# Moving the placing and step planning of a second edge list to between two graph walks, and clearing the sums in one piece

**Profile.** How to read it: one execution, slowest core, us unless ns; L and a number is a source line. 1 busy time by engine, 2 the same in 40 slices (tenths; PEclk the granted TensorE clock), 3 DMA queues, 4 the chain that set the end, 5 groups by cost and what they waited for, 6 DMA issues and landing times. The chain is left out here.

```text
span 5013.7 us, 71099 instructions
## 1 busy us (share of the span) xinstructions
PE 2613.9 (52%) x11994; PEld 1967.2 (39%) x11996; DVE 3117.7 (62%) x11046; ACT 800.1 (16%) x2548; POOL 3125.6 (62%) x3214
## 2 busy tenths in 40 slices
PE   5500265666655554555555555001379999999300
PEld 4300144444434343333333333001257777777200
DVE  8899477777776666888888555653533333333354
ACT  2100011111111110000000000000234444444100
POOL 1131677777765776777777777445467777777722
PEclk9755578777777777777877777555579999999655
DMA  3000344344433444444443444212112222222134
GB/s 99 27 3 6 69 103 105 104 104 105 102 84 80 107 106 85 106 106 103 105 101 99 109 109 105 58 56 60 34 31 38 35 37 36 37 35 37 23 113 150
DMA packets 302918, 377.84 MB, mean 75 GB/s; under 512 B 181383, under 2 KB 214024, under 8 KB 302788
## 3 DMA queue, kind: packets, MB, share of 16 engines
q0 software_dynamic: 136432, 298.94, 26.1%
q1 hardware_dynamic: 144752, 44.72, 3.9%
q10 hardware_dynamic: 21604, 32.98, 1.8%
HBM read 318.88 MB, written 57.65 MB: 75 GB/s over the span
## 5 line engine op out<-in xcount | busy, mean ns | idle before, releaser
L558 POOL DMA_INDIRECT ring<-table,idx x2736 | 2639.9, 965 | 943.3 <-issue 813.7
L908 PE MATMUL bank<-prod,ident 128*128 128x260 f32 x3712 | 1320.0, 517 | 1136.7 <-DVE prod L1486 1133.7
L908 PEld LDWEIGHTS bank<-prod,ident 128*128 128x128 f32 x3712 | 906.3, 256 | 1489.0 <-issue 1317.0
L1463 DVE TENSOR_TENSOR zbuf<-ring,er 128x16 f32<-128x16 f32 x684 | 121.2, 177 | 1143.1 <-DMA ring<-table,idx 759.4
L1486 DVE TENSOR_TENSOR prod<-ring,bank 128x1040 f32<-128x1040 f32 x464 | 571.3, 1231 | 2.5 <-issue 0.4
L1037 PE MATMUL bank<-region 128*128 128x256 f32 x1600 | 436.7, 420 | 73.8 <-ACT region L784 73.8
L670 ACT ACTIVATE bank<-escore 128x20 f32<-128x20 f32 x464 | 88.5, 191 | 2020.0 <-DVE escore L1476 2011.8
L1037 PEld LDWEIGHTS bank<-region 128*128 128x128 f32 x1600 | 313.3, 206 | 169.7 <-ACT region L784 91.1
L1028 PE MATMUL bank<-big,region 128*128 (+1 forms) x3200 | 376.5, 279 | 5.0 <-DVE row_f L1629 5.0
L1028 PEld LDWEIGHTS bank<-big,region 128*128 128x128 f32 x3200 | 367.0, 194 | 22.9 <-issue 22.9
L886 PE MATMUL bank<-ident,region 128*50 128x128 f32 x2 | 0.8, 410 | 488.2 <-DVEq L1278 488.2
(11 more groups left out here) (338 smaller groups left out, 3708.6 us busy)
## 6 DMA issues: line engine op xcount, KB each, us to landing
ring<-table,idx POOLq DMA_INDIRECT x2736
expert_outputs<-region ACTq DMA_DIRECT2D x100, 256.0 KB
region<-expert_outputs SPq DMA_DIRECT2D x50, 512.0 KB, 4.2
idx<-gnn_slots SPq DMA_DIRECT2D x472, 2.0 KB
table<-row ACTq DMA_DIRECT2D x50, 132.0 KB
big<-in_x SPq DMA_DIRECT2D x5, 1280.0 KB, 11.4
region<-in_L_ffn_W SPq DMA_DIRECT2D x2, 2048.0 KB, 12.3
place<-gnn_steps SPq DMA_DIRECT2D x240, 0.0 KB
```

The costliest lines, as they stand in the source:

```text
L558: pool.indirect_dma_start(tile, None, tab, bass.IndirectOffsetOnAxis(ap=index.bitcast(U32), axis=0)).then_inc(sem, 16)
L908: m = pe.matmul(bank[s % 2][:, 0:w], ident[:, :], prod[s % 2][:, r, :], start=(r == 0), stop=(r == ROUNDS - 1))
L1463: m = mine.put(V.tensor_tensor(zbuf[:, :, :], rg[s][:, :, w:w + 4], er[:, hc].unsqueeze(1).to_broadcast([P, ROUNDS, HEADS]), ALU.add))
```

**Starting point.**

| What | us |
|---|---|
| time, median of 3 runs (5012.39 to 5016.23) | 5015.53 |
| profiled execution, own time | 5015.53 |
| its span | 5013.7 |
| GpSimd busy over the span | 3125.6 (62%) |
| VectorE busy over the span | 3117.7 (62%) |
| TensorE busy over the span | 2613.9 (52%) |
| GpSimd idle before ring gathers, 500 to 1425 us, issue | 176.4 |
| the same, put down to VectorE's product | 29.6 |
| clear of `big1` (128x13260 f32) at the start, on GpSimd | 11.242 |
| a clear of 128x400 int32 on VectorE | 0.392 |

**Computes.**

```python
def reference(x, src, dst, ...):
    # _L0_gnn_ref: two layers of
    #   feat = h @ W; e = leaky(el[src] + er[dst]); softmax over the edges of each dst
    #   rst = segment_sum(alpha * feat[src], dst); elu(rst + b)      6250 nodes, 106250 edges
    x = x + _L0_gnn_ref(_layernorm(x, axis=-1), src, dst, ...)
    # _L0_ffn_ref: the same attention with 4 heads x 4 over 131072 + loop edges gives scores,
    #   top 2 of 4 experts, out = sum_e gate_e * (gelu(x @ W1[e] + b1[e]) @ W2[e] + b2[e])
    x = x + _L0_ffn_ref(_layernorm(x, axis=-1)[None], ..., L0_ffn_edge_index)[0]
    return x
```

**Modification.**

`placed`/`places` of the `ffn` list leave the middle of `gnn1`, and `steps` leaves its place behind `fin2`; both now stand between `gnn1` and `gnn2` on VectorE and TensorE. SyncE writes the steps before the second walk instead of behind the sorted list. The turn no longer clears its tile's total; one memset of all of `big1` between the walks does.

```diff
--- before.py
+++ after.py
@@ -515,9 +515,9 @@
             slots_out("gnn")
             lists_in("ffn")
             walk("gnn1")
+            steps_out("ffn")
             walk("gnn2")
             sorted_out("ffn")
-            steps_out("ffn")
             slots_out("ffn")
             sp.wait_ge(S("list_listed"), list_base("ffn", "listed") + 1)
             sp.dma_start(w1_sb, t["L0_ffn_W1"].rearrange("e (k p) f -> p e k f", p=P)).then_inc(S("experts_in"), 16)
@@ -938,7 +938,6 @@
                     hist_edge(False).then_inc(S("list_hist_done"), 1)
                     starts("ffn")
                     ranks("ffn")
-                    places("ffn")
                     with pe.Fori(0, n - HIST_BODIES) as k:
                         for s in range(STEPS):
                             step(k + HIST_BODIES, s)
@@ -1014,8 +1013,9 @@
             ranks("gnn")
             steps("gnn")
             walk("gnn1")
+            places("ffn")
+            steps("ffn")
             walk("gnn2")
-            steps("ffn")
             project("projf", lambda h: wgat[:, h, :], 16 + 8)
             pe.wait_ge(S("experts_in"), 32)
             pe.wait_ge(S("expert_in_kept"), TILES)
@@ -1429,7 +1429,6 @@
                     if s == 2:
                         hold(dve, S("slot_out"), k * 16 + 16)
                         mine.put(V.tensor_copy(gi[0][:, :], home[:, at(1)]))
-                        mine.put(V.tensor_copy(sums[:, at(w)], zero_b[:, 0:1].to_broadcast([P, w])))
                         dve.wait_ge(S("slot_xn"), k + 1)
                         mine(V.tensor_copy(big2[:, at(DIM)], slot_x))
                     if s == 3:
@@ -1542,7 +1541,7 @@
                     if L == "gnn1":
                         slot(*place_of(steps - 1), finished[(steps - 1) // STEPS], mine)
 
-                per = (7 if on_pe else 9) * STEPS + (8 if L == "gnn1" else 0)
+                per = (7 if on_pe else 9) * STEPS + (7 if L == "gnn1" else 0)
                 at = 0
                 if L == "gnn1":
 
@@ -1557,7 +1556,6 @@
                         mine.leave(HIST_TURNS)
                     starts("ffn")
                     ranks("ffn")
-                    placed("ffn")
                     at = HIST_BODIES
                 if L == "gnn2":
 
@@ -1776,7 +1774,10 @@
             lists("ffn")
             walk("gnn1")
             dve.sem_inc(S("gnn1_walked"), 1)
+            placed("ffn")
+            line(V.memset(big1[:, :], 0.0))
             line(V.memset(top[:, :], NONE))
+            steps("ffn")
             walk("gnn2")
             first_gather("fin2", "gnn")
             with dve.Fori(0, PAIRS) as k:
```

**Effect.** New time over old: 1.0059, so slower.

The kernel after takes 5043.98 us (median of 4, 5041.63 to 5048.9) against 5015.47 us: ratio 1.0059, 95% interval 1.0042 to 1.0077, so 28.5 us slower. Its profiled execution took 5050.7 us, with a span of 5048.9 us; the last 6 us of its 35 us over the span before arose behind the ffn projection, in the last walk and the output loop, and are not explained here.

What follows compares the result with a forecast made beforehand. GpSimd's gathers were taken to pace the first walk, with all work between the walks on the path. 62.3 us in, less 27.2 for the placing and 3 for small clears, gave +32 us: 5048 us, range 5036 to 5058.

Steps and rivals of the forecast that it cites:

- Where the change acts: First walk: GpSimd sets the pace, standing 54.95 us for VectorE's list work; between the walks everything added is on the path.
- The placing, 27.2 us out and 27.2 in: Mid first walk, 27.2 us come back in full; between the walks the same 27.2 us are added.
- The large clear: Between the walks: clearing 13260 columns adds an estimated 11.1 us, all on the path.
- The steps, 21.0 us and 3 us for SyncE's write: Between the walks: second list's steps add 21.0 us, SyncE's write and its landing about 3 us more.
- The steps save nothing where they left: At their old place: no saving, since they ran beside GpSimd's 50 source gathers, which take 62 us.
- The small clears, 3 us: First walk: 59 copies, 18 us busy, mostly hidden behind gathers; removing them gives 3 us.

**Why the prediction of 5048 us, slower, was right.**

The main cause of the outcome: the planning steps of the second list left a place where they were hidden behind GpSimd's gathers and came between the two walks, where the whole next stage waits for VectorE. With the steps alone put back the kernel was as fast as the kernel before (ratio 0.9993, interval 0.9984 to 1.0003, against 1.0059 with the full change), and the second walk's first gather came 29 us earlier after the first walk. The clear of all sums costs 14 us there, and the removed small clears give 7 to 12 us; the placing is worth as much in as out. The mechanism of the prediction held; two of its terms were too small, and their errors went opposite ways.

- **Where the change acts.** It was said that GpSimd paces the first walk, that VectorE's list work stops it, and that between the walks GpSimd has nothing to do, so that all that comes in is on the path. GpSimd idled 70.68 us instead of 5.07 us ahead of the second walk's first gather, and 24.78 instead of 54.95 us in the middle of the first walk. That held.
- **The placing, 27.2 us out and 27.2 in.** Out came 27.7 us (from the end of the ranks to the gather that follows, 33.6 us before and 5.9 after); in came 27.8 us (1887.22 to 1915.05 us). With the placing alone put back the ratio was 1.0055, against 1.0059 with the full change. Its half of the change is neutral.
- **The large clear, estimated at 11.1 us from clears of 204 and 400 columns.** The straight line through those two rows (0.23 and 0.392 us) gives 11.0 us, and the clear's row has 11.11 us, but VectorE was held from 1915.05 to 1929.11 us, 14.06 us. This term was too small by 3 us: the recorded duration of a clear was taken for the time that it holds the engine. Leaving it out shortened GpSimd's stall by 14.7 us. The page "VectorE: DVE Perf Modes" of the Trainium skill (section "Zero memsets can be issued as uint32 (trn2)") says that a memset takes one cycle per element whatever its type, and gives 0.96 GHz (section "Specifications"); 13260 columns would be 13.8 us by that, an estimate. The time that the clear holds the engine agrees; its row does not.
- **The steps, 21.0 us and 3 us for SyncE's write.** VectorE's part measured 20.2 us (1929.48 to 1949.72 us). The 3 us had no row behind them; from the write's start to SyncE's first load it was 3.7 us (1949.72 to 1953.43 us), and the rest of the chain to the gather took 6.04 us (5.95 before). In the sum that is right. What the step left out is that the remaining 6 us need not be there either: once VectorE's work stands between the walks, SyncE's loads could run under it, and only the write ahead of them in SyncE's queue stops that. With only that write moved behind the second walk the stall fell by 8.1 us.
- **The steps save nothing where they left.** VectorE's wait for the gathered sources rose there from 36.0 to 65.5 us, and the stretch from the last write of the loop ahead of it to its end took 77.9 us without the steps, 77.4 us with them. That held.
- **The small clears, 3 us.** Left out of the kernel before by themselves, they gave 11.5 us (6.5 to 16.5) by the times and 6.75 us by the timeline of the walk. This is the term that was most off, by some 4 us or more. It was priced from the histogram part alone, and there it was right: GpSimd's waits for VectorE's product (30.2 us) fell to 4.3 us, but most of that was issue time under another name or came back as longer gathers, and the part became 3.0 us shorter. What was missed lies elsewhere: the standstill in the middle of the walk became 2.65 us shorter and the part behind it 1.1 us. Why the standstill shrank, and what the rest of the timed 11.5 us is, stays open.

The terms again, with what they measured in the profile. In: 27.8 + 14.1 + 0.4 (the clear of `top`) + 20.2 + 3.7 + 6.0 - 6.6 (the stretch before) = 65.7 us by the unrounded rows, where 62.3 were forecast. Out: 27.7 us of placing, 7.8 us in the rest of the first walk, where the small clears went, and 1.7 us that were there before the walk began and come from nothing that was changed; together 37.2 us, where 30.2 were forecast. 65.7 - 37.2 = +28.5 us. What came in was 3.4 us dearer and what went out gave 7.0 us more; that the two partly cancelled, to 3.6 us, is luck, and it is why 5048 us lay so near.

**What to carry to other kernels.**

Work that is moved is priced at both places, by what waits there: at the old one the 20 us of steps ended no wait, at the new one they held up the whole next stage. A point where a stage waits for the whole of the one before is a dear place for serial work, and a queue's own order counts there too: put the loads of the next stage ahead of a write that nobody needs yet. And the waits of the pacing engine for another one (here 44, of 0.7 us each, 0.3 us of it its own issue) are not what their removal gives. Compare the same stretch, over the same number of its instructions, busy time and idle time together: in the histogram part 27 us less of waiting for the product were 3.2 us less of time.

**What was not expected of the hardware.**

- The clear of 128x13260 f32 on VectorE has a row of 11.11 us, and ahead of it stand 2.94 us that wait for nothing the profile shows. In the run without it the gap was 0.22 us. So the engine was held for the sum of both, 14.05 us; the same gap of 2.94 us stood ahead of this clear in three other runs, and one of 3.04 us in the run with the placing put back.
- A gather of 0.95 us took 1.05 to 1.45 us now and then in the histogram part, and all 79 such gathers overlapped a comparison of 128x1024 bf16 on VectorE (all 48 in the kernel before). So GpSimd, which waited less, did not go on at the same pace: the 656 gathers took 650.9 us instead of 640.2 us. The overlap is measured; that it is the cause is not shown.
